# A decoder layer on eight cores: index counts multiplied on GpSimd instead of at the transposed rows' eviction, and rotation sums as two operations

### What is the reference?

```python
# self-attention, 32 query and 8 key/value heads of 64, on x of 100 tokens x 256
qkv = layernorm(x) @ qkv_w.T + qkv_b
def rope(x):                      # for q and k
    x1, x2 = split(x, 2, axis=-1)
    return concatenate([x1 * cos - x2 * sin, x2 * cos + x1 * sin], axis=-1)
x = x + attention_with_sinks(rope(q), rope(k), v) @ out_w.T + out_b
x = x + cross_attention(layernorm(x), ctx)           # 16 heads of 16
# feed-forward: columns are taken by an index list, so that a column can be taken
# no time, once, or several times; rows are quantised to fp8 by their own maximum
def qlinear(qx, scale_x, scale, W, idx, out_idx=None):
    Wr = W[:, idx]
    w_scale = max(abs(Wr), axis=1) / 448
    y = qx * scale_x @ (fp8(Wr / w_scale) * w_scale).T * scale
    return y if out_idx is None else y[:, out_idx]
g, u = qlinear(.., w_gate, up_idx, down_idx), qlinear(.., w_up, up_idx, down_idx)   # 704 x 256
x = x + qlinear(quantised(silu(g) * u), .., w_down, down_idx)                       # 256 x 704
```

### Which lines change?

The counts are no longer turned into columns on TensorE. They stay rows, spread over all partitions, ScalarE copies them out of PSUM (`cnt4`, `cnt4u`), and GpSimd multiplies each rounded row block by them in a second operation, after the subtraction. ScalarE's evictions of transposed rows lose their scale and take several blocks of columns at once. The rotation keeps products in the layout (sine or cosine, half), without a negated sine table, so that the sum becomes a subtraction and an addition of 200 columns each. All five lists are laid anew; the diff shows GpSimd's and the beginning of TensorE's.

```diff
     "pe": units("""
-        0.xT.1 0.qk.0 0.qk.1 0.count.u 0.qk.2 0.qk.3 0.count.d 0.qk.4 0.qk.5 0.qk.6 0.qk.7 0.qk.8 0.v.1 0.qk.9
-        0.v.0 1.xT.1 0.sink 1.qk.0 1.qk.1 1.v.1 0.M.a.0.1 0.M.a.0.0 1.qk.3 1.qk.2 0.ctxT 0.M.a.1.1 1.qk.4 1.qk.5
...
+        0.xT.1 0.qk.0 0.qk.1 0.count.u 0.count.d 0.qk.2 0.qk.3 0.qk.4 0.qk.5 0.qk.6 0.qk.7 0.qk.8 0.qk.9 0.v.1
+        0.v.0 1.xT.1 0.sink 1.qk.1 1.qk.0 0.M.a.0.1 1.v.1 0.M.a.1.0 1.qk.2 1.qk.3 0.M.a.0.0 1.qk.4 0.M.a.0.2
+        1.v.0 0.M.a.0.3 0.turn_rows.0 0.M.a.1.2 0.mT.a.0.0 0.M.a.1.1 0.ctxT 1.qk.5 0.M.a.1.3 1.qk.6 0.S.a.0.0
...
     "pool": units("""
-        0.zero 0.ln.1 1.ln.1 0.qk.0 0.split.0 0.qk.1 0.qk.2 0.count.u 0.qk.3 0.qk.4 0.qk.5 0.qk.6 0.qk.7 0.qk.8
-        0.qk.9 0.mask_rows.0 1.qk.0 1.qk.1 0.nrm.1 1.split.0 1.split.1 1.qk.2 1.qk.3 0.round_rows.0 1.split.2
-        1.qk.4 1.split.3 0.mask_rows.1 0.round_rows.1 1.qk.5 0.mask_rows.2 1.split.4 0.round_rows.2 1.qk.6
-        1.split.5 0.mask_rows.3 1.split.6 1.qk.7 1.split.7 0.round_rows.3 0.ln.2.0 1.qk.8 1.qk.9 1.split.8
-        1.split.9 0.mask_rows.4 0.round_rows.4 1.nrm.1 0.mask_rows.5 0.ln.2.1 0.mask_rows.6 0.round_rows.5
-        0.round_rows.6 0.mask_rows.7 0.round_rows.7 1.ln.2.0 0.ln.3.0 0.y.0 0.mask_up 0.h.0 0.ln.3.1 1.ln.2.1
+        0.zero 0.ln.1 1.ln.1 0.qk.0 0.qk.1 0.split.0 0.count.u 0.qk.2 0.qk.3 0.qk.4 0.qk.5 0.qk.6 0.qk.7
+        0.mask_rows.0 0.qk.8 0.qk.9 0.round_rows.0 1.qk.0 1.qk.1 1.split.0 1.split.1 1.qk.2 1.qk.3 0.mask_rows.1
+        1.split.3 1.split.2 1.qk.4 0.round_rows.1 1.qk.5 0.mask_rows.2 1.split.5 1.split.4 0.round_rows.2 1.qk.6
+        1.qk.7 1.split.6 0.mask_rows.3 1.split.7 1.qk.8 0.nrm.1 1.qk.9 1.split.9 1.split.8 0.ln.2.0
+        0.round_rows.3 0.mask_rows.4 0.mask_rows.5 0.round_rows.4 0.ln.2.1 0.round_rows.5 0.mask_rows.6 1.nrm.1
+        0.round_rows.6 0.mask_rows.7 0.round_rows.7 1.ln.2.0 0.ln.3.0 0.y.0 0.ln.3.1 0.mask_up 0.h.0 1.ln.2.1
         0.y.1 0.tq.0 0.h.1 1.ln.3.0 0.tq.1 1.ln.3.1 0.D.0 0.D.1
     """),
...
@@ -207,8 +207,8 @@
         sd_bc = sb("sd_bc", [P, D], F32)
         mask_u = sb("mask_u", [P, D], F32)
 
-        sincos = sb("sin_minus_sin_cosT", [P, 3, N], F32)
-        cosT = sincos[:, 2, :]
+        sincos = sb("sincosT", [P, 2, N], F32)
+        cosT = sincos[:, 1, :]
         bqk = sb("bqk", [P, QP], F32)
         bqs = sb("bqk_scaled", [P, QP], F32)
         bv_bc = sb("bv_bc", [T, 512], F32)
...
@@ -308,7 +308,7 @@
             return QAs[0:T, 8 * F:9 * F] if (g, b) == (1, 1) else tq_rows
 
 
-        rot = ROT[:].rearrange("p (i q n) -> p i q n", i=2, q=4)
+        rot = ROT[:].rearrange("p (i s k n) -> p i s k n", i=2, s=2, k=2)
         rsum = SUM[:].rearrange("p (i k n) -> p i k n", i=2, k=2)
         QA = QAs[:].rearrange("p (h n) -> p h n", h=NH)
         XQ, XKR = RX
@@ -318,7 +318,9 @@
         stage = [x[:].bitcast(F32)[:, 512 * k:512 * k + 512] for x in (QAs, XKs) for k in range(STAGES // 2)]
         wf = [FS[:, i * F:(i + 1) * F] for i in range(4)]
         wq = QTS
+        cnt4 = FB[:, 0:F]
         maskd = FB[:, F:2 * F]
+        cnt4u = FB[:, 2 * F:2 * F + D]
         iota, iota16 = wf[0], FB[:, 0:F // 2].bitcast(F16)
         onehot_d = [FS[:, (2 + c) * F // 2:(3 + c) * F // 2].bitcast(BF16) for c in range(FC)]
         onehot_u = [FS[:, 4 * F + P * c:4 * F + P * (c + 1)].bitcast(BF16) for c in range(CD)]
@@ -326,7 +328,6 @@
         idx_d = sb("idx_d", [P, FC], I32)
         idx_u = sb("idx_u", [P, CD], I32)
         idxf = sb("idxf", [P, FC + CD], F32)
-        cntP = sb("count_columns", [P, CD + FC], F32)
         wr = sb("wr", [P, 2, 3], F32)
         first_act = sb("first_act", [1, 1], F32)
         wsb = FS[:, 4 * F:4 * F + 2 * P].rearrange("p (m n) -> p m n", m=2)
...
+        row_sub = sem("weight_row_sub")
...
@@ -722,14 +724,6 @@
                             k = FL if which == "d" and c == FC - 1 else P
                             ins = pe.matmul(tile(at, *unit)[:, h, 0:w], ones_b[0:k], onehot[c][0:k, h * w:(h + 1) * w],
                                             start=(c == 0), stop=(c == s - 1))
-                    if which == "u":
-                        for c in range(CD + FC):
-                            hot, col = (onehot_u, c) if c < CD else (onehot_d, c - CD)
-                            kk = FL if c == CD + FC - 1 else P
-                            for r in range(len(hot)):
-                                k = FL if r == FC - 1 else P
-                                ins = pe.matmul(tile(at, *unit)[0:kk, 0, 2 * P + 2 * c:2 * P + 2 * c + 2], hot[r][0:k, col * P:col * P + kk],
-                                                ones_b[0:k, 0:2], start=(r == 0), stop=(r == len(hot) - 1))
                     ins.then_inc(full_sem(at, *unit), 1)
                 elif what == "turn rows":
 
@@ -882,11 +876,10 @@
                     act.activation(iota16, iota, ACT.Copy).then_inc(iota_rdy, 1)
                 elif what == "count":
 
-                    wait(act, filled(at, *unit))
-                    act.wait_ge(count_rdy, 1)
-                    act.activation(cntP[:, 0:CD + FC - 1], ps[:, 0, 2 * P:2 * P + 2 * (CD + FC - 1):2], ACT.Copy, scale=0.25)
-                    act.activation(cntP[0:FL, CD + FC - 1:], ps[0:FL, 0, 2 * P + 2 * (CD + FC - 1):2 * P + 2 * (CD + FC - 1) + 1],
-                                   ACT.Copy, scale=0.25).then_inc(free_sem(at, *unit), 1)
+                    w, cnt = (F, cnt4) if unit[1] == "d" else (D, cnt4u)
+                    act.wait_ge(count_rdy, 1 if unit[1] == "d" else 2)
+                    act.activation(cnt.rearrange("p (k n) -> p k n", k=2), ps[:, :, 0:w // 2], ACT.Copy,
+                                   scale=0.25).then_inc(free_sem(at, *unit), 1)
                 elif what == "masks":
 
                     m = (MB["a"] + MB["c"][:1])[unit[1]]
@@ -908,7 +901,7 @@
                     mats, _c, rows, cols = wrows[n]
                     act.wait_ge(row_mask, n + 1)
                     if n >= 1:
-                        act.wait_ge(row_q, n)
+                        act.wait_ge(row_sub, n)
                     act.activation(wf[2][0:rows, 0:len(mats) * cols], wf[1][0:rows, 0:len(mats) * cols], ACT.Abs,
                                    scale=2.0 ** 20).then_inc(row_abs, 1)
                     act.wait_ge(row_max, n + 1)
@@ -925,16 +918,14 @@
                     ps = tile(at, *unit)
                     s = ps[:].bitcast(F16)
                     if mats == ("d",):
-                        for k in range(FC):
-                            kk = FL if k == FC - 1 else P
-                            act.activation(wdT[0:kk, k, c * P:(c + 1) * P], s[0:kk, 0, k * P:(k + 1) * P], ACT.Copy,
-                                           scale=cntP[0:kk, CD + k:CD + k + 1])
+                        act.activation(wdT[:, 0:FC - 1, c * P:(c + 1) * P],
+                                       s[:, 0, 0:(FC - 1) * P].rearrange("p (k n) -> p k n", n=P), ACT.Copy)
+                        act.activation(wdT[0:FL, FC - 1, c * P:(c + 1) * P], s[0:FL, 0, (FC - 1) * P:FC * P], ACT.Copy)
                         ins = act.activation(sd_bc[:, c * P:(c + 1) * P], ps[:, 0, 512 - P:512], ACT.Copy, scale=2.0 / FP8_MAX)
                     else:
                         for m, wT in enumerate((wgT, wuT)):
-                            for k in range(CD):
-                                act.activation(wT[:, k, c * P:c * P + rows], s[:, 0, m * D + k * P:m * D + k * P + rows], ACT.Copy,
-                                               scale=cntP[:, k:k + 1])
+                            act.activation(wT[:, :, c * P:c * P + rows],
+                                           s[:, 0, m * D:(m + 1) * D].rearrange("p (k n) -> p k n", n=P)[:, :, 0:rows], ACT.Copy)
                         for m, out in enumerate((sg_bc, su_bc)):
                             ins = act.activation(out[:, c * P:c * P + rows], ps[:, 0, D + P * m:D + P * m + rows], ACT.Copy,
                                                  scale=4.0 / FP8_MAX)
@@ -1086,10 +1077,15 @@
                     mats, _c, rows, cols = wrows[n]
                     m = len(mats)
                     pool.wait_ge(row_sum, n + 1)
+                    w = wf[3][0:rows, 0:m * cols]
+                    pool.tensor_tensor(w, w, wf[2][0:rows, 0:m * cols], ALU.subtract).then_inc(row_sub, 1)
+                    pool.wait_ge(row_sub, n + 1)
                     if n >= 1:
                         wait(pool, filled(at, "turn rows", n - 1))
-                    pool.tensor_tensor(wq[0:rows, 0:m * cols], wf[3][0:rows, 0:m * cols], wf[2][0:rows, 0:m * cols],
-                                       ALU.subtract).then_inc(row_q, 1)
+                    cnt = cnt4[0:rows, :] if mats == ("d",) else cnt4u[0:rows, :]
+                    pool.tensor_tensor(wq[0:rows, 0:m * cols].rearrange("p (m n) -> p m n", m=m),
+                                       w.rearrange("p (m n) -> p m n", m=m),
```

(69 more changed lines are left out.)

71 lines of the change are left out of this document (19 added, 52 removed).

### Where does the old version spend its time?

How to read it: one execution, slowest core, us unless ns; L and a number is a source line. 1 busy time by engine, 2 the same in 40 slices (tenths; PEclk the granted TensorE clock), 3 DMA queues, 4 the chain that set the end, 5 groups by cost and what they waited for, 6 DMA issues and landing times.

```text
span 219.9 us, 4869 instructions; the slowest of 8 cores (215.4 to 219.9 us)
## 1 busy us (share of the span) xinstructions
PE 187.3 (85%) x1791; PEld 159.5 (73%) x1791; DVE 179.3 (82%) x399; ACT 102.7 (47%) x215; POOL 92.3 (42%) x96
## 2 busy tenths in 40 slices
PE   0399668758899998999989999999999796879692
PEld 0277554546778987999968899989999775857461
DVE  6798999948999998888986778547888798789692
ACT  2428231953277878467435644627240432842211
POOL 4217764775486788476340053232404144332000
PEclk9997979979999999999999999999999999999887
DMA  4894678787533584844210201110000000001001
GB/s 125 235 279 145 173 188 194 188 221 185 132 90 106 158 247 109 206 110 136 43 25 1 71 6 64 23 20 0 3 0 4 0 0 6 0 4 37 0 0 37
DMA packets 24169, 19.64 MB, mean 89 GB/s; under 512 B 16422, under 2 KB 20366, under 8 KB 24146
## 3 DMA queue, kind: packets, MB, share of 16 engines
q1 hardware_dynamic: 23602, 17.89, 31.4%
q0 software_dynamic: 544, 1.44, 2.5%
HBM read 14.30 MB, written 4.51 MB: 86 GB/s over the span
## 4 chain that ended last, share of the span: by engine, by line
PE 55%; DVE 20%; DMA 6%; issue 6%; SPq 5%; ACT 4%; POOL 1%; ACTq 0%; DVEq 0%
PE slot L589 14%; PE slot L665 13%; DVE rope L1361 4%; PE slot L647 3%; PE slot L637 3%; DMA XK<-in_wkvT 3%; PE slot L613 2%; PE slot L676 2%; SPq L569 2%; PE slot L705 2%; PE slot L642 2%; PE slot L643 2%; PE slot L843 2%; DVE wqk_lo L1235 2%; DMA rotated_qk<-split 2%
## 5 line engine op out<-in xcount | busy, mean ns | idle before, releaser
L1115 POOL TENSOR_TENSOR rope_sums<-rope 128x400 f32<-128x400 f32 x20 | 23.2, 1164 | 18.3 <-DVE rope L1361 10.5
L589 PE MATMUL slot<-xT_hi,wqk_hi 128*128 128x200 f16 x80 | 22.5, 281 | 7.9 <-DVE wqk_lo L1235 4.8
L665 PE MATMUL slot<-V,probs 101*100 101x68 f32 x256 | 25.0, 251 | 0.0
L1361 DVE SCALAR_TENSOR_TENSOR rope<-slot,bqk_scaled,sin_minus_sin_cosT 128x400 f32<-128x400 f32 x40 | 23.2, 624 | 1.6 <-PE slot L589 1.5
L665 PEld LDWEIGHTS slot<-V,probs 101*100 101x100 f32 x256 | 24.1, 168 | 0.2
L589 PE MATMUL slot<-xT_lo,wqk_hi 128*128 128x200 f16 x80 | 22.5, 282 | 0.0
L589 PE MATMUL slot<-xT_hi,wqk_lo 128*128 128x200 f16 x80 | 22.4, 279 | 0.0
L1091 POOL TENSOR_TENSOR qT_tT<-ffn_rows 128x512 f16<-128x512 f32 (+2 forms) x8 | 11.3, 1418 | 20.5 <-DVE ffn_rows L1194 20.5
L975 ACT ACTIVATE split<-rope_sums 128x400 f16<-128x400 f32 x20 | 10.5, 534 | 19.6 <-DMA rotated_qk<-split 12.2
L613 PE MATMUL slot<-maskM,idb 100*100 100x400 bf16 x48 | 16.7, 348 | 3.0 <-issue 2.5
L589 PE MATMUL slot<-wo_hi,attn_outT_hi 128*100 128x256 f16 x64 | 17.6, 276 | 0.6 <-DVE wo_lo L1235 0.6
(11 more groups left out here) (245 smaller groups left out, 550.6 us busy)
## 6 DMA issues: line engine op xcount, KB each, us to landing
rotated_qk<-split SPq DMA_DIRECT2D x20, 200.0 KB
QA<-rotated_qk SPq DMA_DIRECT2D x32, 100.0 KB, 3.0
XK<-in_woT SPq DMA_DIRECT2D x8, 256.0 KB, 6.8
QA<-in_wqkT SPq DMA_DIRECT2D x6, 256.0 KB, 6.1
XK<-in_wqkT SPq DMA_DIRECT2D x4, 256.0 KB, 6.7
KA<-rotated_qk SPq DMA_DIRECT2D x8, 100.0 KB, 3.2
ffn_rows<-in_w_down SPq DMA_DIRECT2D x2, 352.0 KB, 3.1
XK<-in_wvT SPq DMA_DIRECT2D x2, 256.0 KB, 9.0
```

The source lines that it names most:

```text
L589: ins = pe.matmul(out, a(x), b(y), start=(first and i == 0), stop=(last and i == len(pairs) - 1))
L665: ins = pe.matmul(tile(at, *t)[0:T, n // 4, (n % 4) * W:(n % 4) * W + W], PR[kind][j % 2][0:keys, n * T:(n + 1) * T], v, start=True, stop= ...
L1115: pool.tensor_tensor(rsum[:, k, :, :], rot[:, k, 2:4, :], rot[:, k, 0:2, :], ALU.add).then_inc(rope_sum, 1)
L1361: ins = dve.scalar_tensor_tensor(out=out, in0=ps[:, 0, h * N:(h + 1) * N].unsqueeze(1).broadcast_to([P, 2, N]), scalar=bqs[:, col:col + 1] ...
```

### How fast was the old version?

| | |
|---|---|
| time, median of 3 runs (lowest to highest) | 221.11 us (220.64 to 222.77) |
| the profiled execution's own time | 221.68 us |
| its span, slowest core | 219.9 us (core 2; the others 215.4 to 219.6) |
| busy: PE, DVE, ACT, POOL | 187.3, 179.3, 102.7, 92.3 us |
| granted TensorE clock, mean of core 2 | 0.964 |

### What was predicted before the run?

The prediction took TensorE to set the end mostly, with GpSimd holding up the first hundred microseconds. It summed 221.1 - 2.0 (count columns) + 1.5 (longer sums) + 1.5 (late row block) = 222.1 us, range 218.2 to 226.5 us.

### Did it help?

The kernel now needs 3.2% more time.

| | before | after |
|---|---|---|
| time, median | 221.44 us (4 runs, 220.64 to 222.77) | 228.66 us (4 runs, 227.94 to 228.90) |
| ratio, 95% interval | 1 | 1.0315 (1.0257 to 1.0372) |
| profiled execution: time, span of the slowest core | 221.68, 219.9 us | 228.90, 227.1 us |
| busy on core 2: PE, DVE, ACT, POOL | 187.3, 179.3, 102.7, 92.3 us | 188.2, 186.5, 98.8, 108.4 us |
| granted TensorE clock, core 2 | 0.964 | 0.943 |

The kernel became 7.2 us slower by the medians, 7.0 us by the ratio. The lists also carry some matmuls that only keep TensorE warm near the end; there the change has 36 for 34 in one place and 2 in a new one, which the diff above doesn't show.

The account below looks back on a forecast made before the run.

Parts of the forecast that it names:

- That TensorE sets the end for the most part: Whole kernel: the chain of waits that ended last is 55% TensorE, 20% VectorE and 1% GpSimd.
- The 2.0 us gained from the count columns: Before the third rotation's product: removing 40 tiny TensorE matmuls, 1.96 us of the chain, gains up to 2.0 us.
- The length of the new GpSimd operations: On GpSimd: two 200-column sums take about 1.22 us, at most 1.49; multiplications by counts take 1.35 or 1.68 us each.
- The 0.15 us for each of the ten first quads, 1.5 us in all,: First ten quads of rotations: the longer GpSimd sums add 0.15 us each on the path, 1.5 us in all.
- The 1.5 us guessed for one row block that comes late to its transposition: Weight rows: one of eight reaches its transposition late and stalls in-order TensorE, a guessed loss of 1.5 us.
- GpSimd's idle time takes up most of it: On GpSimd, busy only 42% of the span: idle time takes up most of the 13 to 18 us added.
- That the new order moves the time by a microsecond or two either way: Other stages: the same work in a slightly other order moves the time by a microsecond or two either way.

### Why was the prediction wrong?

The main cause of the 7.2 us: near 84 to 97 us GpSimd and VectorE blocked each other, VectorE's chain came 3 us late, TensorE stood for 2.99 us and then ran at half clock for 3.4 or 6.8 us. With the same instructions and only two units moved in the lists so that the two engines meet less, the kernel took 224.21 us, 1.3% above the one before in place of 3.2%. That is 4.0 us by the ratios, of the 7.0 us that the ratio gives the whole change.

- **That TensorE sets the end for the most part** held (51% of the chain that ended last). It is also how a small VectorE delay grew: the idle stretch was paid once as idle time and again as half clock. In the kernel with the same instructions and the two units moved, VectorE's seventh attention output came 3.2 us sooner, and the addition of the second sequence's attention to X, some 12 us later, 5.2 us sooner. The last 2 us fall where only the kernel after has half clock; that the clock cost them is read from the trace and was not tried by itself.
- **The 2.0 us gained from the count columns** was the first step that failed. TensorE's 40 tiny matmuls (1.96 us in the chain) did vanish, but VectorE took their place there: a piece of the chain was read as a price. Three pairs of kernels differ in the way of the counts alone. Without the columns the tenth rotation of the first group ended 0.3 us sooner with one sum on the new lists (37.38 for 37.64 us), 0.5 us later with two sums on them (38.29 for 37.77 us), and 0.1 us sooner with two sums on the old lists (39.21 for 39.29 us): about nothing. With the lists of after and one sum, the kernel with count columns was slower as a whole than the one without (224.95 against 222.01 us); but its trace has the four splits holding up a gather (3.17 us for about 1 us) and a scale of 1.86 us, so that is no clean price of the columns either.
- **The length of the new GpSimd operations** was right: 1.32 us for two sums (1.22 to 1.49 forecast), 1.31 and 1.67 us for a multiplication by counts (1.35 and 1.68).
- **The 0.15 us for each of the ten first quads, 1.5 us in all,** is not far off where only the length counts: with the two sums alone put into the kernel before, the tenth rotation ended 0.9 us later and the kernel took 222.38 us, 0.5% more. It misses by a factor of four in the kernel after: with one sum put back there it took 222.01 us, 5.8 us less by the ratios. Three microseconds of work can't cost 5.8 us by their length; they moved the mask from ahead of four VectorE splits to behind them.
- **The 1.5 us guessed for one row block that comes late to its transposition** did not come: in the kernel after TensorE waited for no row block on any core. The kind of loss exists. With the code of after on the lists of before, where nothing was laid for the longer row work, TensorE stood for three blocks (0.98, 0.68 and 1.04 us), the clock halved behind the third on seven of eight cores, and the kernel took 229.57 us. With the lists of after, the 11.5 us of multiplications taken out gave back only 1.7 us (226.13 us), within the noise.
- **"GpSimd's idle time takes up most of it"** is the step that failed most. It treats an engine as alone with its work. With the new order and 16 us more on GpSimd, VectorE, with no new work, was 7 us busier on core 2; with the same added work in the old order it was only 1.3 us busier. One scale of two columns took 3.39 us for 0.17 us. The sum had no term for such a meeting.
- **That the new order moves the time by a microsecond or two either way** was too narrow: the lists of after under the code of before took 224.95 us, 2.1% more than before (1.3 to 3.0%), so 4.7 us by the ratio.

Some 3 us between the kernel with the two units moved and the one before are not assigned. Two sums are about 1 us of it by the run on the old lists, and one sum on the new lists is within 0.1 to 1.0% of before. The meetings that remain (the mask 2.46 us for 1.26, the scale 1.04 us for 0.17, an earlier scale 0.85 us for 0.17) are part of it by the trace, not by a run.

On the mechanism, the Trainium skill (page "SBUF — State Buffer", section "Who interferes with whom") states that VectorE and GpSimd share a pair of memory ports as an exclusive lock: an operation of VectorE with two inputs in SBUF keeps out a GpSimd operation that reads SBUF, and a scale by a constant can take the pair as well, when its operands meet certain conditions. The rows agree: the four splits have two SBUF inputs, the mask ended 1.13 us after them, and the rotation that was put between the splits has one input in PSUM and let it in (2.46 us in place of 4.10 us). That the ports are what the two engines wait for is the skill's account; the runs show who waits and for how long, not for what. By the same section the one that issues first holds the pair, for its one instruction. Here the mask was issued 0.48 us ahead of the first split and waited all the same, and the scale waited through several operations (3.39 us, the longest of them 1.26 us); the measurement decides.

### What carries over to other kernels?

Before work is put on GpSimd, look for the stretches where VectorE runs operations with both inputs in SBUF back to back, and where GpSimd runs without a gap: what starts just behind such a run pays for all of it, and in this case half a microsecond more or less upstream decided who did (a mask issued 1.00 us ahead of four splits passed, one issued 0.48 us ahead waited for them). Look for operations far above the shortest of their own group, since a blocked one is booked as busy and no view of waits names it. When a delay makes TensorE stand for a microsecond or more, look in the granted clock for what followed. And repair the order (a GpSimd unit moved to an idle stretch, an operation on PSUM put between two splits) before work is taken away, but look at what the moved unit meets in its new place: here the bias addition lengthened another scale to 0.85 us.

### What did the runs show of the hardware that was not expected?

- A VectorE operation behind a gapless run of GpSimd is not let in at each boundary between two operations. In the kernel after the scale of two columns waited past four of them and ended 0.06 us after the run's last operation began (94.95 and 94.89 us, 3.39 us in all). With the same instructions and two units moved it again ended just after the run's last operation began (93.05 and 92.99 us, 1.04 us in all), and so with the counts as columns again (93.48 and 93.41 us, 1.58 us). The eight cores agree in all three kernels (0.05 to 0.09 us). Why it is let in there and not sooner no run shows.
- A GpSimd gather of rows is held up as well behind four VectorE operations with two SBUF inputs: 3.17 us for about 1 us (84.66 to 87.83 us, the last of the four ending at 86.96 us).
- The blocking repeats to a few hundredths: 3.36 to 3.39 us and 4.10 to 4.11 us on eight cores whose masks started up to 3 us apart. It looks like a property of the order, and not like noise.
- An idle stretch of 3 us of TensorE after a busy one was followed by half clock on eight of eight cores. One of 1.1 to 1.2 us between 92 and 98 us was followed by it on one of eight cores with the lists alone changed, on three with the new lists, two sums and count columns, and on none with the code alone changed; in that last kernel one of 1.04 us near 133 us was, on seven. So the length of the stretch alone doesn't tell.
